# Experts stage of a six-stage fp32 network: the shared expert's columns moved to the front, the router interleaved with them, and the owners' table widened from 64 to 128 rows

### What is the reference?

```python
def _L1_ffn_ref(hidden_states, gate_w, w_gate, w_up, w_down, sw_gate, sw_up, sw_down):
    ...
    logits = jnp.einsum('th,eh->te', x, gate_w)
    scores = jax.nn.softmax(logits, axis=-1)
    topk_w, topk_idx = jax.lax.top_k(scores, K)
    topk_w = topk_w / jnp.sum(topk_w, axis=-1, keepdims=True)
    combine = jnp.zeros((T, E), dtype=x.dtype)
    combine = combine.at[jnp.arange(T)[:, None], topk_idx].add(topk_w)
    g = jnp.einsum('th,ehi->tei', x, w_gate)
    u = jnp.einsum('th,ehi->tei', x, w_up)
    a = jax.nn.silu(g) * u
    a = a * combine[:, :, None]
    y = jnp.einsum('tei,eih->th', a, w_down)
    sg = x @ sw_gate
    su = x @ sw_up
    y = y + jax.nn.silu(sg) * su @ sw_down
...
x = x + _L1_ffn_ref(_layernorm(x, axis=-1), L1_ffn_gate_w, ...)
```

### What was edited?

The shared expert's columns come first, padded to three whole tiles, so that the routed experts fill the other 22 exactly; there are still 25 tiles. Units of the three shared tiles multiply silu and value alone: they have no matmul with the owners' table and no second multiplication. In the first block the units of three groups' shared tiles go first (9 units), then their other two tiles, then the fourth group. The router loses its own part: its steps stand between the first ten units on every engine, in the banks of the picked weights, and TensorE waits for the finished table in the tenth unit. The split of the first block's weights moves into the last norm, on ScalarE between its steps and on GpSimd. The tables of owners and combine weights get 128 rows, of which the last 64 are zero.

```diff
+    TILES, BLOCKS, SHARED = 5, 5, 3
...
+
+    FIRST_ORDER = ([(g, t) for g in range(NG - 1) for t in range(SHARED)]
+                   + [(g, t) for g in range(NG - 1) for t in range(SHARED, TILES)]
+                   + [(NG - 1, t) for t in range(TILES)])
+    ORDER = [(g, t) for g in range(NG) for t in range(TILES)]
+    EARLY = (NG - 1) * SHARED
+    FIRST_KEEPS = 2 * (NG - 1) + 1
+    FIRST_ROUTED = NG * (TILES - SHARED)
...
-        pick = s.sb("pick", [2 * ROWS, 2, BH], F32R)
-        parts = s.sb("combine_parts", [2 * ROWS, NB * T], F32R)
...
+        pick = s.sb("pick", [P, 2, BH], F32R)
+        parts = s.sb("combine_parts", [P, NB * T], F32R)
...
-            nc.scalar.activation(pick[:, w, :], raw_rows[:, :], ACT.Copy).then_inc(rows_set, 1)
+            nc.scalar.activation(pick[0:2 * ROWS, w, :], raw_rows[:, :], ACT.Copy).then_inc(rows_set, 1)
...
-                                   "by_expert", "e_kept", "ranked", "combined", "turned", "split"))
-
-            @block.gpsimd
-            def _(pool):
-                for k in range(PIECES):
...
-
+        def ahead_pool(pool):
+            nc.gpsimd.memset(pick[2 * ROWS:P, :, :].bitcast(F32), 0.0).then_inc(blanked, 1)
+            nc.gpsimd.memset(parts[2 * ROWS:P, :].bitcast(F32), 0.0).then_inc(blanked, 1)
+            pool.wait_ge(blanked, 2)
+            for k in range(PIECES):
+                set_rest(pool, 0, 0, k)
+
+        def ahead_act(g):
+            for k in range(max(0, PIECES * (g - 1) // NG), PIECES * g // NG):
+                set_head(nc.scalar, 0, 0, k)
+
+        before((ahead_sync, ahead_pool, ahead_act))
...
+        g_bank = weight_bank[0][:, 0:CH * EXPERTS]
+        e_bank = [weight_bank[k][0:EXPERTS, :] for k in range(2)]
+        l_bank = weight_bank[0][:, 0:NB * EXPERTS].rearrange("p (b e) -> p b e", b=NB)
+        c_bank = [weight_bank[(g + 1) % 2][0:ROWS, :] for g in range(NG)]
...
+            def opening(b):
+                return isinstance(b, int) and b == 0
+
+            def unit(b, u):
+
+                g, t = (FIRST_ORDER if opening(b) else ORDER)[u]
+                starts = (0, SHARED) if opening(b) and g < NG - 1 else (0,)
+                ends = (SHARED - 1, TILES - 1) if opening(b) and g < NG - 1 else (TILES - 1,)
+                return g, t, t in starts, t in ends
+
+            def routed(b, u):
+
+                return not opening(b) or unit(b, u)[1] >= SHARED
+
...
+                if u < 2 and opening(b):
+                    return
+                if opening(b) and not routed(b, u - 2):
+                    eng.wait_ge(hidden_made, u - 1)
+                elif u >= 2:
+                    eng.wait_ge(scaled_made, weights_before(b, u - 2) + 1)
+                else:
+                    eng.wait_ge(scaled_made, (b - 1) * UNITS + FIRST_ROUTED + u - 1)
...
-                    if t == 0:
-                        wait(pe, y_kept, m)
+                    if first:
+                        wait(pe, y_kept, kept)
...
+                def score_experts(g):
+                    pe.wait_ge(gate_kept, 2)
+                    wait(pe, e_kept, g - 1)
+                    here = slice(GB * g, GB * g + GB)
+                    for c in range(CH):
+                        nc.tensor.matmul(e_bank[g % 2], gh[:, c, :], XH[:, c, here, :], start=c == 0, stop=False)
+                        nc.tensor.matmul(e_bank[g % 2], gh[:, c, :], XL[:, c, here, :], start=False, stop=False)
+                        last = nc.tensor.matmul(e_bank[g % 2], gl[:, c, :], XH[:, c, here, :],
+                                                start=False, stop=c == CH - 1)
+                    last.then_inc(by_expert, 1)
...
+                def turn_chosen(g):
+                    pe.wait_ge(combined, 1)
+                    wait(pe, parted, g - 1)
+                    for b in range(GB):
+                        last = nc.tensor.transpose(c_bank[g][:, b * T:(b + 1) * T], chosen[:, GB * g + b, :], ident[:, :])
+                    last.then_inc(turned, 1)
...
+                pe.wait_ge(blanked, 2)

                 def body(b, w):
                     pe.wait_ge(head_set, (b + 1) * PIECES)
                     pe.wait_ge(rest_set, (b + 1) * PIECES)
-                    pe.wait_ge(rows_set, b + 1)
+                    if not opening(b):
+                        pe.wait_ge(rows_set, b + 1)
                     for u in range(UNITS):
-                        n, g, t, r = b * UNITS + u, u // TILES, u % TILES, u % 2
-                        for bank, at, free, made in ((gate_bank, UP, silu_made, gate_made),
-                                                     (value_bank, VALUE, scaled_made, value_made)):
-                            wait(pe, free, n - 1)
+                        n, r = b * UNITS + u, u % 2
+                        g, t, _, _ = unit(b, u)
+                        if opening(b) and u == 0:
+                            turn_gate()
+                        if opening(b) and 1 <= u <= 2:
+                            score_experts(2 * u - 2)
+                            score_experts(2 * u - 1)
+                        if opening(b) and u == 3:
+                            turn_scores()
+                        for bank, at, made in ((gate_bank, UP, gate_made), (value_bank, VALUE, value_made)):
+                            if bank is gate_bank:
+                                wait(pe, silu_made, n - 1)
+                            else:
+                                value_read(pe, b, u)
                             for c in range(CH):
                                 cols = slice(at + c * BH + t * P, at + c * BH + (t + 1) * P)
                                 last = product(bank[r][:, :], WH[:, w, cols], WL[:, w, cols],
                                                XH[:, c, GB * g:GB * g + GB, :], XL[:, c, GB * g:GB * g + GB, :],
                                                c == 0, c == CH - 1)
                             last.then_inc(made, 1)
-                        wait(pe, hidden_made, n - 1)
-                        nc.tensor.matmul(weight_bank[r][:, :], pick[:, w, t * P:(t + 1) * P],
-                                         parts[:, g * GT:(g + 1) * GT], start=True, stop=True).then_inc(weight_made, 1)
+                        if opening(b) and u == EARLY - 1:
+                            for h in range(2):
+                                turn_chosen(h)
+                        if opening(b) and u == EARLY:
+                            for h in range(2, NG):
+                                turn_chosen(h)
+                            pe.wait_ge(parted, NG)
+                            pe.wait_ge(rows_set, 1)
+                        if routed(b, u):
+                            wait(pe, hidden_made, n - 1)
+                            nc.tensor.matmul(weight_bank[r][:, :], pick[:, w, t * P:(t + 1) * P],
+                                             parts[:, g * GT:(g + 1) * GT], start=True, stop=True).then_inc(weight_made, 1)
...
-                        wait(act, scaled_made, n - 1)
+                        value_read(act, b, u)
                         nc.scalar.activation(silu[:, r, :], gate_bank[r][:, :], ACT.Silu).then_inc(silu_made, 1)
                         if begun(b, u, 1):
                             head(n - 1, 1 - r)
+                        if opening(b) and 1 <= u <= 2:
+                            keep_scores(2 * u - 2)
+                            keep_scores(2 * u - 1)
+                        if opening(b) and u == 3:
+                            exponentials()
+                        if opening(b) and u == EARLY - 1:
+                            split_chosen(0)
+                            split_chosen(1)
+                        if opening(b) and u == EARLY:
+                            split_chosen(2)
+                            split_chosen(3)
...
+                keep_gate()
+                set_rows(act, 0, 0)
...
+                def route(u):
+
+                    if u == 3:
+                        shift_scores()
+                        softmax()
+                    if u == 4:
+                        best(0, NB)
+                        dve.wait_ge(ranked, NB)
+                        step(nc.vector.memset(top[:, :, TOP:8], UNUSED))
+                        mark(0, NB // 4)
+                    if u == 5:
+                        mark(NB // 4, NB)
+                    if u == 6:
+                        combine()
+                    if u == EARLY - 1:
+                        split_rest(0)
+                        split_rest(1)
...
+                        if not routed(b, u):
+                            wait(dve, hl_made, n - 1)
+                            nc.vector.tensor_tensor(hidden[:, r, :], silu[:, r, :], value_bank[r][:, :],
+                                                    ALU.mult).then_inc(hidden_made, 1)
+                            if opening(b):
+                                route(u)
+                            continue
...
```

(150 more changed lines are left out.)

13 lines of the change are left out of this document (6 added, 7 removed).

### What does the profiler show before the change?

The page is one execution under the profiler, slowest core; times in us unless marked ns, Lnnn a source line. Parts: engine busy times, 40 slices in busy tenths (PEclk is TensorE's granted clock), DMA queues, the critical chain, the costliest instruction groups (busy, mean ns, idle before and its releaser), DMA issues. The chain is left out here.

```text
span 1897.8 us, 21149 instructions
## 1 busy us (share of the span) xinstructions
PE 1410.0 (74%) x6771; PEld 1040.6 (55%) x6772; DVE 1143.3 (60%) x1542; ACT 714.3 (38%) x1541; POOL 750.0 (40%) x621
## 2 busy tenths in 40 slices
PE   4999999999971002304768888693269999999997
PEld 3888888888861001103323232373247777777776
DVE  4444444444448987889479999769943333333333
ACT  3344444444433224764455545232033232323221
POOL 2333233323103643182166666567323333334321
PEclk8999999999985555757789999786569999999999
DMA  6221102100000011000000000100110101010001
GB/s 190 55 45 45 37 10 44 44 0 0 0 1 0 0 39 42 0 0 0 13 0 0 1 1 0 45 1 0 46 45 1 46 1 46 1 46 1 0 1 45
DMA packets 38225, 42.31 MB, mean 22 GB/s; under 512 B 4881, under 2 KB 34497, under 8 KB 38017
## 3 DMA queue, kind: packets, MB, share of 16 engines
q1 hardware_dynamic: 38144, 41.30, 7.8%
HBM read 39.19 MB, written 2.10 MB: 22 GB/s over the span
## 5 line engine op out<-in xcount | busy, mean ns | idle before, releaser
L1886 POOL TENSOR_TENSOR moe_hidden_rest<-moe_hidden,moe_hidden_head 128x512 fp32r<-128x512 f32 x100 | 128.3, 1283 | 305.7 <-ACT moe_hidden_head L1857 305.7
L1925 DVE TENSOR_TENSOR moe_scaled<-moe_silu,moe_value_bank 128x512 f32<-128x512 f32 x100 | 68.8, 688 | 291.4 <-PE moe_value_bank L1812 291.4
L360 POOL TENSOR_TENSOR attn_probs<-attn_probs,attn_inverse_sums 128x512 f32<-128x512 f32 x64 | 66.7, 1042 | 352.0 <-DVE attn_inverse_sums L514 352.0
L1420 POOL TENSOR_TENSOR s_u<-s_dx,s_b_rows 128x1024 f32<-128x1024 f32 x64 | 151.5, 2370 | 88.7 <-ACT s_b_rows L1391 88.7
L1864 ACT ACTIVATE moe_silu<-moe_gate_bank 128x512 f32<-128x512 f32 x100 | 59.8, 598 | 335.8 <-PE moe_gate_bank L1812 335.8
L1448 DVE TENSOR_TENSOR_SCAN s_h<-s_decay,s_u 128x1024 f32<-128x1024 f32 x64 | 146.1, 2283 | 8.0 <-ACT s_decay L1400 8.0
L1349 PE MATMUL s_y_bank<-s_hc,all_ident 128*128 128x512 f32 x256 | 135.8, 655 | 2.5 <-ACT s_y L1381 1.5
L558 ACT ACTIVATE attn_probs<-attn_s_bank,attn_neg_max 128x128 f32<-128x128 f32 x256 | 90.6, 366 | 66.9 <-DVE attn_neg_max L507 66.9
L531 ACT ACTIVATE attn_probs_turned<-attn_t_bank 128x512 f32<-128x512 f32 x64 | 38.2, 597 | 165.5 <-PE attn_t_bank L398 165.5
L842 PE MATMUL ffn_back<-all_ident,all_y 128*128 128x128 f32 x32 | 7.3, 423 | 123.3 <-PEq L69 123.3
L500 DVE TENSOR_SCALAR attn_keys<-attn_k_bank,attn_bk 128x512 f32<-128x512 f32 x64 | 48.0, 751 | 72.3 <-PE attn_k_bank L379 72.3
(11 more groups left out here) (317 smaller groups left out, 4255.1 us busy)
## 6 DMA issues: line engine op xcount, KB each, us to landing
moe_raw<-in_moe_gate SPq DMA_DIRECT2D x5, 640.0 KB, 5.2
moe_raw<-in_moe_value SPq DMA_DIRECT2D x5, 640.0 KB, 6.6
moe_raw<-in_moe_down SPq DMA_DIRECT2D x5, 640.0 KB, 8.0
all_x<-in_x SPq DMA_DIRECT2D x4, 512.0 KB, 5.6
all_y<-in_ctx SPq DMA_DIRECT2D x1, 2048.0 KB, 12.5
attn_codes<-in_L_attn_wq_codes SPq DMA_DIRECT2D x8, 256.0 KB, 2.6
attn_scales<-in_L_attn_wq_scales SPq DMA_DIRECT2D x32, 64.0 KB, 3.4
attn_codes<-in_L_attn_wk_codes SPq DMA_DIRECT2D x8, 256.0 KB, 3.7
```

What stands on the lines that cost most here:

```text
L1420: nc.gpsimd.tensor_tensor(u[:, n % RING, :, :].rearrange("p c (b t) -> p c b t", b=GB), dx[:, :, GB * g:GB * g + GB, :], b_rows[:, k % (2 ...
L1886: nc.gpsimd.tensor_tensor(HL[:, r, :], hidden[:, r, :], HH[:, r, :].bitcast(F32), ALU.subtract).then_inc(hl_made, 1)
L1925: nc.vector.tensor_tensor(scaled[:, r, :], silu[:, r, :], value_bank[r][:, :], ALU.mult).then_inc(scaled_made, 1)
```

### How fast was the old version?

| | |
|---|---|
| time, median of 3 launches (lowest, highest) | 1882.17 us (1880.72, 1896.48) |
| profiled execution: its time, its span | 1899.59 us, 1897.8 us |
| TensorE busy in the span | 1410.0 us (74%), 6771 matmuls |
| VectorE, ScalarE, GpSimd busy | 1143.3, 714.3, 750.0 us |
| 1387 to 1413 us (most of the router): TensorE busy, granted clock | 14.13 us, 0.65 |
| 1423 to 1885 us (units): granted clock | 1.00 |
| 1503 to 1600 us of these: TensorE busy | 96.98 of 97.00 us, 391 matmuls |
| the same stretch: VectorE, ScalarE, GpSimd busy | 32.82, 28.74, 37.03 us |
| the 16 turns of the logits behind the scores | 1.16 us, from 1391.66 us |
| loads of the first weights | issued 1356.14 to 1359.00 us; median from issue to landing 8.0 us for the last |

### What happened to the run time?

Run time went down by 2.8%.

The changed kernel took 1836.13 us in the median (1833.15 to 1837.81); the kernel before, beside it, 1887.38 us (1880.72 to 1896.48). The ratio is 0.9724, with a 95% interval of 0.9673 to 0.9774. In two later comparisons of seven launches each the kernel before took 1883.39 and 1882.43 us, so the change is worth 46 to 51 us.

A forecast was written before the change was run, and what follows sets the result against it. TensorE's issue time was taken to set the pace of the units. Savings of 35 us (rows), 7.5 us (shared units) and 9 us (start) sum to 51.5 us off 1882: 1831 us, range 1816 to 1856 us.

The forecast's parts named there:

- main step: Units' picking matmul: its excess comes from the change of rows; 128 rows remove it in 88 units, 35 us.
- the gap around the picking matmul: In each unit on TensorE: three steps around the 64-row matmul take 1.08 us instead of 0.68, excess 0.40 us.
- The 12 shared units: Shared expert's units: they drop the picking matmul and its excess, 0.63 us each, 7.5 us.
- The start: Router's first step to first unit, 25.1 us: units begin where the router did; 25.1 - 10.7 - 5 = 9 us gained.
- the router's own work on TensorE: Moved between the units: 24 scoring matmuls 5.5 us, turns 0.4, 1.2 and 3.6 us, 10.7 together.
- 4 us of waits: Tenth unit's wait for two copies and differences of the table, about 2 us; handovers of scores and exponentials, maybe 2.
- 1 us in the norm: Last norm: its second root waits for the weights' landing, perhaps 1 us.
- the pace of all other matmuls: TensorE in the units: neighbouring matmuls start 0.22 to 0.23 us apart.
- The rival of the prediction: Handover gap stays, router chain stalls TensorE 25 us, work and norm add 16: about 1891 us; slower by over 1%, 0.03.

### Why was the prediction right in its main step and 5 us too low?

The time was forecast at 1831 us in a range of 1816 to 1856 us; it was 1836.13 us.

**The main cause is the row count of the owners' table.** The prediction took the gap around the picking matmul, 0.40 us a unit, for a price of its 64 rows among matmuls on 128. That step was right. The kernel before with both tables on 128 rows, and nothing else changed, took 1843.80 us against 1883.39 us: 39.6 us, most of the gain. The changed kernel with the tables back on 64 rows took 1873.63 us, 37.5 us more. In both pairs the row of this matmul reads `64*128` with the gap and `128*128` without it, and the steps around it go from about 0.31, 0.43 and 0.34 us to 0.23 us each. The predicted 35 us for the 88 units that keep the matmul were 35.9 us from the last norm on. The Trainium skill says on the page "TensorEngine Tiling (Array Packing)", section "Tiling Modes", that a change of the tiling mode drains TensorE; the trace agrees in that the steps into 64 rows and back are 0.40 us longer, but it does not show the drain itself.

**The 12 shared units** were to give 7.5 us, their picking matmul and its gap. No run tried this by itself; it rests on the measured gap.

**The start** was forecast at 9 us: 25.1 us from the router's first step to the first unit, less 10.7 us of the router's own work on TensorE, 4 us of waits and 1 us in the norm. The traces bear out about 10. The units begin 0.29 us after the router's first step, which frees 24.9 us. From the first unit to the end norm TensorE takes 454.7 us (1369.46 to 1824.19), against 440.4 us (1391.94 to 1832.35) with the router in one piece ahead of the units: 14.3 us more. But in that run the first unit was at the full granted clock, 1.00, and took 2.86 us for its first twelve matmuls, as against 5.29 us in the changed kernel (1369.46 to 1374.75) and 4.78 us in the kernel before (1408.29 to 1413.07), where they began at half the clock (granted 0.50), 0.43 us apart. The kernel before:

```profile
1408.85 0.63 PE L1811 MATMUL moe_gate_bank<-moe_xh,moe_weight_rest 128*128 128x512 f32 x1
1409.28 0.63 PE L1812 MATMUL moe_gate_bank<-moe_xl,moe_weight_head 128*128 128x512 f32 x1
...
1413.07 0.49 PE L1842 MATMUL moe_weight_bank<-moe_combine_parts,moe_pick 64*128 64x512 f32 x1
```

So 1.9 us of the 14.3 us (4.78 - 2.86) were there before the change, and the router's steps between the units cost 12.4 us. The norm is held up by 2.8 us: the heads of the weights are taken ahead of its second root, and ScalarE stood 4.58 us for the landing of the weights. 24.9 - 12.4 - 2.8 is 9.7 us. A second pair agrees: the kernel before on 128 rows and the changed kernel with the unit's tiles where they lay before take 502.8 and 489.1 us from the last norm on; the 13.7 us between them, less twelve picking matmuls of 0.227 us, leave 11.0 us. That the sum came out so close is in part luck: the router's own steps took 8.7 us and the waits 2.4 us, both less than forecast, the norm lost more, and the clock was in no term. Both parts of the start were needed: with the router's steps in one piece ahead of the units the stage took 10.1 us more, with the first weights split after the norm instead of in it 8.2 us more.

**The step that failed is a term that was not in the sum.** The prediction took the pace of all other matmuls as given, 0.22 to 0.23 us. In the changed kernel the step grew, from 0.227 to 0.233 us in the projection and a little less in the gate, since the router's tiles now lie ahead of the units' tiles in local memory. Allocating the units' tiles first, with no other edit, took the unit from 4.37 to 4.31 us and the kernel to 1829.88 us, 6.3 us less, of which the traces give 5 to 6 us to the units. Without this cost the forecast of 1831 us would have been met within 2 us. Added up, 35.9 + 7.5 + 9.7 us less 6 us is 47 us, where the two traces lie 45.6 us apart from the last norm on.

What stays open is why those places are slower: only one other placing was tried, and the gate, whose operands did not move, lost pace too.

The rival of the prediction, a gap that belongs to the handover and a router chain that stalls TensorE, is refuted in its first half by the two runs that changed the rows alone and in its second by the trace, where the longest wait for the router is 1.55 us.

### What carries over to other kernels?

Look at the distance between starts around any matmul whose row count differs from its neighbours': the page counts the busy engine as busy, and only the starts show what the switch costs. Zero rows up to the neighbours' count left the matmul its step of 0.23 us here and saved about 0.40 us each time. Hiding a serial chain at the start of a stage needs every leg of it hidden, here the ranking and the weight split; and when tiles change their lifetime, compare the pace of the untouched instructions, since their addresses have moved.

### What did the runs show of the hardware that was not expected?

TensorE's pace changed with the place of the unit's tiles: 0.227 us between starts of 512 columns with them in their old place; with them 13,760 bytes further on, 0.233 us in the projection, which reads two of them, and 0.230 us in the gate, which reads none, at a granted clock of 1.00 both times. The Trainium skill says on the page "SBUF — State Buffer", section "SBUF: two separate sides", that TensorE waits for no other engine there; the runs do not tell whether another engine has a part in this, but the place alone was worth 5 to 6 us.

The long convolution, which the change does not touch, runs in one of two rhythms. With one VectorE instruction of 10.5 us in it, it took 142.3 us (kernel before) or 140.1 us (weights split after the norm) from its first load to the last norm; without one 125.2 us (changed kernel). VectorE and GpSimd work on the same tiles in it. The same page of the Trainium skill says that VectorE and GpSimd share a port pair that one of them holds for a whole instruction; a wait for one such instruction does not explain a VectorE instruction of 10.5 us, where its kind takes at most 1.9 us in the other rhythm. Timeline of the two engines there, in the kernel before (the long instruction is the first of the five):

```profile
1269.59 16.93 POOL L1563 TENSOR_TENSOR conv_weighed<-conv_kv,conv_xt 128x192 f32<-128x192 f32 x25
1276.81 12.66 DVE L1563 TENSOR_TENSOR conv_weighed<-conv_kv,conv_xt 128x448 f32<-128x448 f32 x5
```

GpSimd runs 25 instructions without a pause, 15 of them inside the long one, which ends 0.8 us after the last of them. So VectorE may have lost the ports to GpSimd many times in a row; no run here tried it.
